# Attention and experts on eight cores: a new load order, permuted weight columns read by the matmul, and maxima turned by VectorE

### What does this kernel compute?

```python
q = einsum('oc,bct->bot', Wq, layernorm(x)) + bq      # 16 heads of 16 channels
k = einsum('oc,bct->bot', Wk, ctx) + bk
v = einsum('oc,bct->bot', Wv, ctx) + bv
p = softmax(einsum('bhkt,bhks->bhts', q, k) / 4)
x = x + einsum('oc,bct->bot', Wo, einsum('bhts,bhks->bhkt', p, v)) + bo
h = layernorm(x)
idx, weight = argmax and max of softmax(h @ Wr.T + br)  # one of 8 experts
x = x + weight * B[idx] @ (A[idx] @ h) / 64
```

### What does the change do?

The DMAs of the weights go straight into `wk` and `wq`, and the projection reads the permuted columns from there, as two matmuls of 64 columns for one of 128. The biases, the second batch's x and bv are loaded by the same queue as the weights, behind them. The second batch's statistics leave the steps and stand between VectorE's low parts of the first batch. Three warm-up matmuls are left of five. The maxima are split before they are turned; VectorE turns them, in blocks of 32 x 32, and each of the four blocks is carried by a DMA of its own. The first value projections and parts of the second batch's take other places in the steps.

```diff
-WARM_UPS = 5
+WARM_UPS = 3
...
-    "value_first": [(0, 0), (0, 1)], "key0": [(1, 1), (2, 0)], "key1": [(2, 1), (3, 0)], "query0": [(3, 1), (4, 0)],
-    "query1": [(4, 1), (5, 0)], "value_second": [(7, 1), (8, 1), (9, 1), (10, 1)],
+    "value_first": [(0, 1), (1, 0)], "key0": [(1, 1), (2, 0)], "key1": [(2, 1), (3, 0)], "query0": [(3, 1), (4, 0)],
+    "query1": [(4, 1), (5, 0)], "value_second": [(5, 1), (6, 1), (7, 1), (8, 1)],
...
-        max_rows = sb("max_rows", [4 * PIECES, 2, P], F32R)
+        max_parts = sb("max_parts", [P, 2, 2, 2 * PIECES], F32R)
+        max_rows = sb("max_rows", [P, 32])
...
             def stack_max(n):
 
                 b, q = n // QUADS, n % QUADS
-                for m, done in enumerate((max_hi_done, max_lo_done)):
-                    sp.wait_ge(done, n + 1)
-                    to = q_stack[b][SPARE + 32 * m:P:HALF, 2 * q:2 * q + 2, :]
-                    sp.dma_start(to.bitcast(F32), max_rows[:, m, :].bitcast(F32)).then_inc(max_rows_in[q], 16)
+                sp.wait_ge(max_turned, n + 1)
+                for block in range(PIECES):
+                    to = q_stack[b][SPARE:P:32, 2 * q:2 * q + 2, :].rearrange("r i (s n e) -> r i s n e", n=4, e=32)
+                    sp.dma_start(to[:, :, :, block, :].bitcast(F32), max_rows[32 * block:32 * block + 32, :]).then_inc(max_rows_in[q], 16)
...
-            sp.dma_start(wk_raw[:, :, :], wk_t).then_inc(first_weights_in[0], 16)
-            sp.dma_start(wq_raw[:, :, :], wq_t).then_inc(first_weights_in[1], 16)
+            sp.dma_start(wk[:, :, :], wk_t).then_inc(first_weights_in[0], 16)
+            sp.dma_start(wq[:, :, :], wq_t).then_inc(first_weights_in[1], 16)
+            load_bias(bk_sb, bk, bk_in)
+            load_bias(bq_sb, bq, bq_in)
             sp.dma_start(wv[:, :, :], wv_t).then_inc(first_weights_in[2], 16)
+            load_x(1)
+            sp.dma_start(bv_sb[:, :], bv.partition_broadcast(P)).then_inc(bv_in, 16)
...
             stack_chunk(0, 0)
-            load_x(1)
             load_ctx(1)
...
-            load_bias(bk_sb, bk, bk_in)
-            load_bias(bq_sb, bq, bq_in)
-            act.dma_start(bv_sb[:, :], bv.partition_broadcast(P)).then_inc(bv_in, 16)
             fill_rows(q_stack[0][:, 0:4, :], 0.0, q_stack_set[0])
             fill_rows(k_stack[1][:, 0:4, :], 1.0, k_stack_set[CH])
-            act.wait_ge(first_weights_in[0], 16)
-            pair_heads(wk, wk_raw)
-            act.wait_ge(first_weights_in[1], 16)
-            pair_heads(wq, wq_raw)
...
-            def max_low(n):
-
+            def split_max(n):
+
+                dve.wait_ge(max_done, TURN_EVERY * (n + 1))
+                stand_alone(dve, passed)
+                nc.vector.tensor_copy(max_parts[:, :, 0, :], neg_max[:, n % QUADS, :, :]).then_inc(max_hi_done, 1)
                 dve.wait_ge(max_hi_done, n + 1)
-                nc.vector.tensor_tensor(max_rows[:, 1, :], bank_of[f"max{n}", 0][0:4 * PIECES, 0:P], max_rows[:, 0, :],
+                nc.vector.tensor_tensor(max_parts[:, :, 1, :], neg_max[:, n % QUADS, :, :], max_parts[:, :, 0, :],
                                         ALU.subtract).then_inc(max_lo_done, 1)
+
+            def turn_max(n):
+
+                if n:
+                    dve.wait_ge(max_rows_in[(n - 1) % QUADS], 16 * PIECES * ((n - 1) // QUADS + 1))
+                dve.wait_ge(max_lo_done, n + 1)
+                nc.vector.transpose(max_rows[:, :], max_parts[:, :, :, :].rearrange("p a m k -> p (a m k)").bitcast(F32)
+                                    ).then_inc(max_turned, 1)
...
+                    if g % QUADS == 0 and 0 < g <= STEPS_ALL and i == 0:
+                        split_max(g // QUADS - 1)
                     if g < STEPS_ALL:
                         row_max(g // STEPS, g % STEPS // PIECES, g % PIECES, i)
-                    if at in DVE_AT["statistics1"]:
-                        statistics1(1, DVE_AT["statistics1"].index(at))
-                    if at in DVE_AT["aggregate1"]:
-                        c = DVE_AT["aggregate1"].index(at)
-                        mean_variance(1, c, stats1, mean_var1, stats1_done, 2 + c)
-                    if g % QUADS == 0 and 0 < g <= STEPS_ALL and i == 1:
-                        max_low(g // QUADS - 1)
+                    if g % QUADS == 0 and 0 < g <= STEPS_ALL and i == 0:
+                        turn_max(g // QUADS - 1)
...
-            for name in PROJECTIONS[0]:
-                low_part(name)
+            low_part("k0")
+            low_part("q0")
+            statistics1(1, 0)
+            low_part("k1")
+            statistics1(1, 1)
+            for c in range(CH):
+                mean_variance(1, c, stats1, mean_var1, stats1_done, 2 + c)
+            low_part("q1")
...
-                last = nc.tensor.matmul(bank_of[name, batch][:, :], weights[:, kc, P * c:P * c + P],
-                                        source[batch][:, kc, :], start=kc == 0, stop=kc == CH - 1)
+                paired = weights[:, kc, P * c:P * c + P].rearrange("p (m a) -> p a m", a=2)
+                for a in range(2):
+                    rows = slice(HALF * a, HALF * a + HALF)
+                    last = nc.tensor.matmul(bank_of[name, batch][rows, :], paired[:, a, :], source[batch][:, kc, :],
+                                            start=kc == 0, stop=kc == CH - 1)
...
-            def turn_max(n):
-
-                if n < BATCHES * QUADS - 1:
-                    wait_for_slot(turn_slot(n))
-                else:
-                    wait_for_bank(f"max{n}", 0)
-                pe.wait_ge(max_done, TURN_EVERY * (n + 1))
-                nc.tensor.matmul(bank_of[f"max{n}", 0][0:4 * PIECES, 0:P],
-                                 neg_max[:, n % QUADS, :, :].rearrange("p a k -> p (a k)"),
-                                 ident[:, :], start=True, stop=True).then_inc(max_turned, 1)
```

More of the change, by code:

```diff
@@ L106 @@
 ACT_AT = {
-    "value_first": (1, 0), "k0": (2, 2), "xn": [(2, 3), (3, 0)], "k1": (3, 2), "q0": (4, 3), "q1": (5, 2),
-    "split_router": (5, 3), "value_second": [(8, 4), (10, 4)], "split_a": [(9, 0), (10, 0)],
+    "value_first": (1, 0), "k0": (2, 2), "xn": [(1, 1), (1, 2)], "k1": (3, 2), "q0": (4, 3), "q1": (5, 2),
+    "split_router": (5, 3), "value_second": [(7, 4), (9, 4)], "split_a": [(9, 0), (10, 0)],
     "split_b": [(20, 1), (21, 1)], "x_turn": [(29, 0), (30, 0)], "logits": (32, 1), "logit_exp": (32, 3),
@@ L112 @@
 DVE_AT = {
-    "statistics1": [(1, 0), (1, 1)], "aggregate1": [(1, 2), (1, 3)],
     "residual": [(25, 2), (27, 0)], "statistics2": [(25, 3), (27, 1)], "aggregate2": [(26, 1), (27, 3)],
@@ L120 @@
 }
[L123 to L130, removed]
 def stand_alone(eng, sem):
@@ L152, in split @@
             return sb(f"{name}_hi", shape, F32R), sb(f"{name}_lo", shape, F32R)
-        wq_raw = sb("wq_raw", [P, CH, C])
-        wk_raw = sb("wk_raw", [P, CH, C])
         wq = sb("wq", [P, CH, C])
@@ L233, in xattn_experts @@
         bank_of = {turn: banks[name] for name, turns in BANK_TURNS.items() for turn in turns}
-        for n in range(BATCHES * QUADS - 1):
-            bank_of[f"max{n}", 0] = s1_bank[turn_slot(n) % S1_BANKS]
         first_weights_in = [sem(f"{name}_in") for name in ("wk", "wq", "wv")]
@@ L251, in xattn_experts @@
         x_again_in = [sem(f"x{b}_again_in") for b in range(BATCHES)]
-        weights_paired = sem("weights_paired")
         shift1_done = sem("shift1_done")
@@ L365, in store, with load_bias @@
                 sp.dma_start(out_view[b, :, t, :], y_out[:, t, :]).then_inc(out_stored[t], 16)
+            def load_bias(to, bias, done):
+                for side, half in enumerate(bias.rearrange("(m a) c -> a m c", a=2)[a] for a in range(2)):
+                    sp.dma_start(to[HALF * side:HALF * side + HALF, :], half).then_inc(done, 16)
             load_x(0)
             load_ctx(0)
-            sp.dma_start(wk_raw[:, :, :], wk_t).then_inc(first_weights_in[0], 16)
-            sp.dma_start(wq_raw[:, :, :], wq_t).then_inc(first_weights_in[1], 16)
+            sp.dma_start(wk[:, :, :], wk_t).then_inc(first_weights_in[0], 16)
+            sp.dma_start(wq[:, :, :], wq_t).then_inc(first_weights_in[1], 16)
+            load_bias(bk_sb, bk, bk_in)
+            load_bias(bq_sb, bq, bq_in)
             sp.dma_start(wv[:, :, :], wv_t).then_inc(first_weights_in[2], 16)
+            load_x(1)
+            sp.dma_start(bv_sb[:, :], bv.partition_broadcast(P)).then_inc(bv_in, 16)
             def load_later_weights():
@@ L570, in v_out @@
                                bank_of[f"v{half}", batch][:, :]).then_inc(v_plain_done, 1)
[L572 to L577, removed]
             def x_turn(batch, t):
@@ L598, in layernorm1 @@
                                      scale=rstd1[:, c:c + 1]).then_inc(xn_done, 1)
-            def pair_heads(to, raw):
-                nc.scalar.copy(to[:, :, :].rearrange("p k (c a m) -> p (k c) a m", c=CH, a=2),
```

(45 more changed lines are left out.)

### Where does the old version spend its time?

One profiled execution on the slowest core, in us unless ns is written; L12 is line 12 of the kernel. 1 busy time (PEld: TensorE's weight loads), 2 busy tenths in 40 slices (PEclk: granted clock), 3 DMA queues, 4 the chain that ended last, 5 costly groups with the idle time before them and its releaser, 6 DMA issues.

```text
span 182.8 us, 2302 instructions; the slowest of 8 cores (178.5 to 182.8 us)
## 1 busy us (share of the span) xinstructions
PE 160.7 (88%) x783; PEld 72.5 (40%) x783; DVE 122.7 (67%) x225; ACT 101.2 (55%) x179; POOL 37.3 (20%) x59
## 2 busy tenths in 40 slices
PE   3959989997999997997896999896999999989891
PEld 1324632334334432332332333323544434667680
DVE  6514596588576989899899979995545504673531
ACT  1924694436589878585986745784265973021110
POOL 8200007453008203010383006511000000020000
PEclk9999995798799999999999999999999999999998
DMA  4845899109815015000000000000000001001002
GB/s 116 180 135 194 202 398 358 56 10 379 305 27 212 0 33 203 0 4 2 4 3 0 4 0 4 2 2 4 0 7 0 0 0 57 0 11 50 0 25 92
DMA packets 7916, 14.06 MB, mean 77 GB/s; under 512 B 1376, under 2 KB 1760, under 8 KB 7904
## 3 DMA queue, kind: packets, MB, share of 16 engines
q1 hardware_dynamic: 7440, 13.78, 22.8%
q10 hardware_dynamic: 464, 0.13, 0.4%
HBM read 6.44 MB, written 1.05 MB: 41 GB/s over the span
## 4 chain that ended last, share of the span: by engine, by line
PE 65%; DVE 18%; DMA 5%; ACT 5%; issue 3%; POOL 1%; SPq 1%; POOLq 0%; DVEq 0%
PE pv_bank L1006 15%; PE s_bank L976 11%; DVE neg_max L708 11%; PE s_bank L1039 6%; PE s_bank L991 5%; PE s_bank L1162 5%; DMA wk_raw<-wk_t_dram 5%; PE s_bank L1139 5%; PE side_bank L1039 3%; PE side_bank L1075 2%; ACT probs L547 2%; PE s_bank L1075 2%; DVE stats L765 2%; PE side_bank L1139 2%; PE s_bank L1116 2%
## 5 line engine op out<-in xcount | busy, mean ns | idle before, releaser
L708 DVE TENSOR_REDUCE neg_max<-s_bank 128x1 f32<-128x512 f32 x128 | 81.0, 678 | 17.7 <-PE s_bank L976 17.6
L547 ACT ACTIVATE probs<-s_bank 128x512 f32<-128x512 f32 x128 | 68.4, 601 | 31.8 <-PE s_bank L991 30.3
L976 PE MATMUL s_bank<-k_stack,q_stack 64*128 64x512 f32 x128 | 47.3, 472 | 5.7 <-DVE neg_max L708 4.6
L991 PE MATMUL s_bank<-q_stack,k_stack 64*128 64x512 f32 x128 | 46.4, 467 | 1.2 <-ACT probs L561 0.6
L976 PEld LDWEIGHTS s_bank<-k_stack,q_stack 64*128 64x128 f32 x128 | 20.3, 189 | 44.2 <-DVE neg_max L708 36.6
L1006 PE MATMUL pv_bank<-probs,v_ones 128*32 128x512 f32 x256 | 34.9, 617 | 3.4 <-DVE turned L734 2.3
L991 PEld LDWEIGHTS s_bank<-q_stack,k_stack 64*128 64x128 f32 x128 | 19.8, 186 | 7.4 <-ACT probs L547 5.5
L487 POOL TENSOR_SCALAR var_eps<-mean_var 128x1 f32<-128x1 f32 (+1 forms) x6 | 1.5, 247 | 71.0 <-DVE mean_var L770 71.0
L1006 PEld LDWEIGHTS pv_bank<-probs,v_ones 128*32 128x32 f32 x256 | 5.3, 109 | 12.8 <-issue 7.5
L1243 PE MATMUL pv_bank<-v_ones,ident 128*128 128x512 f32 x10 | 6.5, 811 | 3.1 <-POOL v_ones L432 3.1
L1039 PE MATMUL s_bank<-ctx,wk 128*128 128x512 f32 x12 | 7.0, 697 | 2.4 <-ACT wk L602 2.2
(11 more groups left out here) (134 smaller groups left out, 197.2 us busy)
## 6 DMA issues: line engine op xcount, KB each, us to landing
k_stack<-k_hi SPq DMA_DIRECT2D x8, 256.0 KB, 3.0
q_stack<-q_hi SPq DMA_DIRECT2D x8, 256.0 KB, 3.1
xn<-x_dram SPq DMA_DIRECT2D x4, 256.0 KB, 3.9
ctx<-ctx_in_dram SPq DMA_DIRECT2D x2, 512.0 KB, 6.3
k_stack<-k_lo SPq DMA_DIRECT2D x4, 256.0 KB, 2.8
q_stack<-q_lo SPq DMA_DIRECT2D x4, 256.0 KB, 4.1
out_dram<-y_out SPq DMA_DIRECT2D x4, 256.0 KB, 2.0
ctx<-a_t_dram SPq DMA_DIRECT2D x1, 512.0 KB, 4.5
```

Of the source, the lines that this page charges most:

```text
L547: nc.scalar.activation(probs[:, step % 2, i ^ 1, :], s2_bank[(batch * UNITS + 4 * step + i) % S2_BANKS][:, :], ACT.Exp, scale=SCALE).then_ ...
L708: nc.vector.tensor_reduce(neg_max[:, q, i % 2, PIECES * (i // 2) + piece:PIECES * (i // 2) + piece + 1], s1_bank[s1_slot(unit) % S1_BANKS] ...
L976: nc.tensor.matmul(s1_bank[slot % S1_BANKS][:, :], queries[:, rows], keys, start=True, stop=True).then_inc(s1_ready, 1)
L991: nc.tensor.matmul(s2_bank[unit % S2_BANKS][:, :], keys[:, rows], queries, start=True, stop=True).then_inc(s2_ready, 1)
```

### How long did it take before?

| what | value |
|---|---|
| time, median of 3 runs | 185.05 us (183.38 to 185.17) |
| profiled execution's own time | 184.63 us |
| span of the slowest core (core 4) | 182.8 us |
| spans of the eight cores | 178.5 to 182.8 us |
| TensorE busy | 160.7 us (88%) |
| VectorE busy | 122.7 us (67%) |
| ScalarE busy | 101.2 us (55%) |
| chain that ended last | TensorE 65%, VectorE 18%, DMA 5%, ScalarE 5% |

### What was expected?

The prediction took loads to bound the kernel up to the first scores, TensorE for six steps, then mostly VectorE's row maxima. Terms 1.2 + 2.0 + 1.5 - 0.7 = 4.0 us off 185.05 gave about 181.0 us, range 177.0 to 184.8.

### What happened to the run time?

The changed kernel took 193.5 us (median of 4 runs, 192.97 to 193.94) where the kernel before took 185.0 us: a ratio of 1.05, 95% interval 1.04 to 1.06. Ratios leave out the executions that the record marks as slow, so they can differ from the quotient of the medians. In all five executions on record two to eight cores ran at a mean granted TensorE clock of about 0.84, and they alone set the time, while the other cores were no slower than before.

A forecast was written before the change was run, and what follows sets the result against it.

The forecast's parts named there:

- The strongest way to end slower: Shorter warm-up: clock at half before weights land, first projections nearly twice as long, about 187 us; slower by over 1%: 0.12.
- The gain of 4.0 us: Whole kernel: 1.2 + 2.0 + 1.5 - 0.7 = 4.0 us less than 185.05, about 181.0 us.
- The start, 1.2 us from the copy and an earlier wk: Before the first projection: ScalarE's 0.66 us copy and 0.14 us issue go, wk lands tenths earlier; about 1.2 us less.
- The projections in two halves, 0.7 us lost: Each projection: two overlapping matmuls of 64 columns, with 0.7 us allowed for strided weights and the joints.
- The second batch's projections 2.0 us earlier: Between first maxima: context lands sooner, two 0.60 us statistics leave VectorE's chain; first key projection starts about 2 us earlier.
- The maxima, 1.5 us: Per quad, some 0.6 us replaces 0.63 wait and 0.28 subtraction; TensorE keeps its bank; about 1.5 us saved in all.
- A chance of 0.12 for slower: Whole kernel: the chance given to ending slower by over 1%, beside 0.72 for faster and 0.16 for within 1%.

### Why was the prediction wrong?

**The main cause.** The changed kernel was slower because pairs of neighbouring cores ran at a granted TensorE clock of 0.81 from about 13 us to about 173 us: in the profiled execution cores 6 and 7 took 191.2 and 190.4 us, cores 0 to 5 took 176.5 to 180.5 us. It did so in 17 of its 18 executions (5 of 5, 8 of 8, 4 of 5), the kernel before in 1 of 36. With five warm-up matmuls in place of three and nothing else altered, the kernel took 180.65 us on a chip where it took 193.79 us with three; with projections of 128 columns and ScalarE's copies of the weights put back, and three warm-ups, it took 182.69 us there. Over two chips the two repairs had no core below a mean clock of 0.85 in 8 and in 15 executions. The changed kernel was run on only one of these two chips, where it was held in 4 of 5 executions against 0 of 4 and 0 of 11. So in the changed kernel both the shorter warm-up and the 64-column projections are needed for the low clock. That these two are enough without the new load order is not shown, and by what mechanism they act is not settled.

**The step that failed.** The sum took every term at the clock of the kernel before, and the only loss of clock that it allowed for was half clock until the first projections were over. It had no term for a clock that stays down. The runs showed 0.81 for some 160 us on two to eight cores, 13 us on the slowest.

**The strongest way to end slower** was named as the shorter warm-up, with the clock falling to half until the first projections were over, about 187 us. One of the right parts was suspected, for the wrong reason. The half clock does come, on cores 1 and 4 of the profiled execution; core 1's matmuls stand so in the timeline (start us, us):

```profile
3.15 4.65 PE L1206 MATMUL pv_bank<-v_ones,ident 128*128 128x512 f32 x6 [3.15 <-POOL v_ones L425]
10.14 3.63 PE L1015 MATMUL s_bank<-ctx,wk 128*64 128x512 f32 x8 [2.34 <-DMA wk<-wk_t_dram]
13.50 1.99 PE L1015 MATMUL s_bank<-xn,wq 128*64 128x512 f32 x8
```

The warm-up is over 2.34 us before wk has landed, and the first projection (eight records) takes 3.63 us where the next takes 1.99. That cost the core under 2 us, and it ended at 179.2 us. What set the time was a third level of the clock, of which the trace of the kernel before had shown nothing, and which lasts 160 us. Were TensorE the limit throughout, 160 us at 0.81 (0.8125 in the records) would cost an estimated 160 x 0.1875 = 30 us; core 6 is 13.3 us behind core 0 (191.2 less 177.9). Probably this is because VectorE sets the pace of much of the middle: its row maxima take a median of 681 ns on core 6 as on core 0, while the matmuls with the values take 701 ns against 593.

**The gain of 4.0 us.** Without the low clock the kernel is faster: 180.65 us with five warm-ups, ratio 0.986 (0.978 to 0.994) to the kernel before on the same chip. The forecast had been 181.0 us with three, and that it comes so near is luck: the terms of the sum came out differently, and the middle core gained 1.75 us and not 4.0. The time is that of the slowest core, and in two traces of the kernel before this core (182.8 and 183.2 us) had stretches at half clock (28 to 34 and 26 to 32 us), where in the trace with five warm-ups the slowest core took 177.9 us and none of the eight left full clock before its last 2 us. Medians over cores of one pair of runs on one chip, eight cores of the kernel before and the six undisturbed ones of the changed kernel, starts in us:

| | before | changed | gained |
|---|---|---|---|
| first projection | 10.0 | 9.25 | 0.75 |
| first score tile | 19.1 | 18.65 | 0.45 |
| first exponential | 39.5 | 38.15 | 1.35 |
| last exponential | 148.15 | 147.05 | 1.10 |
| end of the span | 179.05 | 177.3 | 1.75 |

- *The start, 1.2 us from the copy and an earlier wk.* The first projection came 0.75 us earlier. The term had been read on the slowest core, whose TensorE waited 2.19 us for the copy; on four of the eight cores of the kernel before in this pair the first projection follows the warm-up with no wait for the copy on record. Of the 0.75 us, 0.3 were lost before the first score, which in both kernels can wait for six stacking DMAs issued one after the other and for the last of them to land. On core 0 of the first trace of each kernel this landing takes 3.95 us in the changed kernel and took 3.07 us before. The earlier loads of the second batch's x and of bv share that queue; that they are the reason is not shown. The line of before:

```profile
16.63 3.07 DMA q_stack<-q_lo
```

- *The projections in two halves, 0.7 us lost.* Nothing was lost: eight records of halves take 1.89 us on an undisturbed core, four of 128 columns took 1.88 us. The two halves do overlap.
- *The second batch's projections 2.0 us earlier.* The first of them started 0.7 us earlier (23.36 us for 24.07, medians), 0.25 us more than was won at the first score. By the first exponential 1.35 us are won in all, so this term was worth about 0.9 us. The statistics did leave VectorE's chain, but the first split of the maxima came into it, between the second batch's query projections. The longest cast, 0.89 us on core 0 of the first trace where the median is 0.18, is the first and lies on the chain; why it is so long is not shown:

```profile
30.47 0.91 DVE max_parts L683
```

- *The maxima, 1.5 us.* The price was right: 0.55 us of VectorE's work a quad for 0.28 us and a wait of 0.63 us, where 0.6 us had been expected (the 0.3 us saved would be 2.4 us over eight quads, of which the sum counted 1.5 without a reason). Little of the gain arrived. From the first exponential to the last row maximum the cores take a median of 88.3 us before and 87.9 us after, 0.4 us less; from there to the last exponential 20.25 us before and 20.8 us after. So from the first to the last exponential it is 108.55 us before and 108.7 us after. The rows of single cores, first and last start among them, say the same; the kernel before, core 1:

```profile
L547 ACT ACTIVATE probs<-s_bank x128: 570/598/646, 39.0 to 147.6; 128x512 f32<-128x512 f32 x128
...
  PE s_bank L991: 30.7, 35
```

The changed kernel on the same chip, core 1, undisturbed:

```profile
L540 ACT ACTIVATE probs<-s_bank x128: 570/597/667, 38.1 to 146.7; 128x512 f32<-128x512 f32 x128
...
  PE s_bank L964: 34.6, 36
```

108.6 us both times, and ScalarE waits 3.9 us longer for TensorE before its exponentials. In this term the step that failed was to take VectorE's saved time for time of the loop.

**The range.** The range, 177.0 to 184.8 us, held the kernel that the sum described and not the one that ran. A chance of 0.12 for slower was too low for a change that alters what TensorE does in its first 10 us on all eight cores at once.

### What carries over to other kernels?

When a kernel gets slower and every engine's work is nearly the same, look at the span and the granted clock of each core first: 13 us stood in two cores of eight here, and in no wait of the chain. Treat the warm-up and the first dense matmuls as one thing to be measured together on several chips; in the changed kernel two parts of which either alone was harmless (180.65 us with the halves and the long warm-up, 182.69 us with the short warm-up and 128 columns) took 193.79 us together on the same chip. And price what an engine saves only if the stage ends with that engine's work: 0.36 us less of VectorE in each of eight quads came to 0.4 us at the last row maximum and to nothing at the last exponential.

### What was not expected of the hardware?

- TensorE's granted clock has a level of 0.81 (0.8125 in the records) beside full speed, 2.4 GHz, and half, 1.2 GHz. The Trainium skill, in "TensorE: Matmul & The Clock Gate", section "Seeing it yourself", tells of a peak-current limiter at 13/16 of the clock, 1.95 GHz, for a whole die. The level agrees with the trace's 0.81. The whole die does not: with cores 2 to 5 at 0.83 to 0.84, their die neighbours 0, 1, 6 and 7 stood at 0.999 to 1.000. In every execution that was held for long the held cores come in neighbouring pairs, one to four of them. In the short stretches on one chip whole dies did go to 0.81 together: with five warm-ups, cores 0 to 3 until about 23 us and cores 4 to 7 until about 33 us. That the cause is current, no run here shows.
- How long it lasts depends on more than the instructions. On one chip, four kernels (the changed one with one of two parts undone, and the kernel before with one of two parts of the change) fell to 0.81 for 4 to 15 us and recovered, with 180.76 to 182.87 us for the profiled executions; on two others those same repairs or the kernel before showed no such stretch in their traces, and the changed kernel held it for some 160 us. The changed kernel was not run on the first of these. In its three traces the held cores get full clock back at 173 to 177 us, each by its own time, when they have 14 to 18 us still to go and TensorE of the other cores is running out of work (173 to 177 us). That the load of the whole chip decides would fit this; no run tests it.
- The changed kernel's fifth execution on the third chip, with no core below 0.98, took 182.31 us, the four others 192.75 to 194.64 us: the same program on the same chip.
